# Normalising every other node block on VectorE beside the last source stage of a four-layer graph network

## The chip, the cores and the metric

The kernel runs on one core of a Trainium2 chip. The metric is the device time of one execution in microseconds (us). Engines are named as in the profile: PE (TensorE, with PEld for its weight loads), DVE (VectorE), ACT (ScalarE), POOL (GpSimd) and SP (SyncE, which issues most transfers).

## The reference, cut to what matters

50,000 nodes of 128 features go through four graph layers over 12,500 edges. Each layer normalises its input, applies a relu, adds a product with a square weight and what the edges bring, and adds all of it to the input. All data is float32.

```python
h = jnp.maximum(_layernorm(x, axis=-1), 0.0)
x = x + _L2_gnn_ref(h, ...)      # third layer: h @ loop_w + h_bias + sums of modulated messages
h = jnp.maximum(_layernorm(x, axis=-1), 0.0)
x = x + _L3_gnn_ref(h, ...)      # fourth layer: h @ W_self.T + (sums of h[src]) @ W_neigh.T + biases
```

The third and the fourth layer are the kernel's last phase, the one that the change touches.

## The kernel before, in words

The program has three phases with a barrier between them; in the profile their buffers begin with `a_`, `b_` and `c_`. In the last phase most of the 50,000 nodes get nothing from an edge, so two kinds of work run side by side.

**Node work** is the stage `n` (class `LastNodes`). It takes 98 blocks of 512 nodes (128 partitions with four rows of 128 features each) through both layers in one go. The layers are numbered k = 0 and k = 1. For a block b and a layer k there are these steps: statistics on DVE (`bn_stats`, line 194, then small operations on lines 201 to 240, which run for two blocks at once), the root on ACT (line 224), the normalising on ACT (`apply`, line 246: four activations that compute relu(x * rstd + shift), one for each row of a partition), the turn on PE (four transposes into one bank, line 2181), the lift on ACT (a copy of the turned block from the bank into `c_n_hT`, line 2161), the product on PE (lines 2190 and 2192) and the addition to the input on DVE (line 2142). SP loads the blocks (line 2118) and stores the results (line 2125). The normalised block lies in `c_n_hn`, two buffers deep for each layer.

**Edge work** is a chain of stages: `f` (class `Film`, the messages of the third layer, 25 blocks), `d2` (the sums at the destinations), `s3` (the sources' messages of the fourth layer, 25 blocks, a `RowStage`), and `d3` (the fourth layer at the destinations, scattered into the output by POOL). `s3` has its own statistics (line 194), normalising (246), turn (615), lift (583), product (641) and a copy of its message from the bank (589). POOL fetches rows of it with four indirect transfers for each block (line 447). In `f`, POOL fetches with lines 1948 and 1957, DVE masks with line 1978, and PE multiplies with lines 2065 (`relate`) and 2075 (`films`).

**The order** on every engine comes from one list of places. Each stage has a place for each of its blocks and some more for the lags of its steps (`n` has 114, from 0 to 113), and every engine walks the list and, at a place p of a stage, issues those steps of the stage whose lag fits: a step with lag g works on block p - g. Engines run in order, so a step that waits holds up all that stands behind it on its engine. `woven` makes the list: it deals the 114 places of `n` out among the places of the edge stages, in shares that the numbers in `each` weigh.

```python
each = {"weights": 0, "f": 4, "totals4": 8, "d2": 3, "s3": 5, "totals5": 8, "d3": 5}
plan = woven(edge, len(places("n", st["n"])), "n", "totals5")
```

So before the change one node place follows nearly every place of `s3`, and places 76 to 113 of `n` stand behind the first place of `s3`. At a node place p, DVE adds (lags 15 and 8), takes statistics (lags 2 and 8), and finishes rstd and shift of earlier blocks; ACT lifts layer 1 (lag 13), normalises layer 0 (lag 5), lifts layer 0 (lag 6), normalises layer 1 (lag 11) and takes roots (lags 2 and 8). Since the small operations are done for two blocks at once, odd places carry `parts`, `spreads` and `variance` on DVE and the roots on ACT, and even places carry `inverse` and `shifts`.

Of the kernel before, what the change touches and what calls it, by code (L numbers as in the profile page):

```python
# [9 lines left out]
ALU = mybir.AluOpType  # L10
# [3 lines left out]
TPB = 4  # L14
# [2068 lines left out]
class LastNodes(Stage):  # L2083


    DX, D3, DY, DN, DH = 9, 7, 3, 2, 2

    def __init__(self, w, c, count, source, out, tail, banks):
        self.w, self.c, self.nc, self.count, self.source, self.out, self.tail = w, c, w.nc, count, source, out, tail
        self.xs = [w.ring("n_x2", self.DX), w.ring("n_x3", self.D3), w.ring("n_y", self.DY)]  # L2090
        self.depth = (self.DX, self.D3, self.DY)
        self.hn = [w.ring(f"n_hn{k}", self.DN) for k in range(2)]
        self.hT = [w.sb(f"n_hT{k}", [P, self.DH, BLK]) for k in range(2)]
        self.p_t, self.p_y = banks[0], banks[1:3]
        self.lns = [Moments(w, MomentTiles(w, f"n_ln{k}", 8), f"n_ln{k}", count, 2) for k in range(2)]
        self.loaded, self.stored = w.landing("n_loaded", self.DX), w.landing("n_stored", self.DY)
        self.norm_ready, self.turned, self.hT_ready, self.multiplied, self.x_ready = (
            [w.sem(f"n_{n}{k}") for k in range(2)] for n in ("norm", "turned", "hT", "mult", "x"))
        self.layers = (("loop_w", "h_bias"), ("W_self", "b_last"))
        self.last_lag = 16  # L2100

    def x(self, k, b):
# [26 lines left out]
    def vector(self, dve):  # L2129
        nc = self.nc  # L2130

        def statistics(k, b):
            self.ready(dve, k, b)
            self.lns[k].statistics(self.x(k, b), b)

        def add(k, b):
            dve.wait_ge(self.multiplied[k], b + 1)
            if k == 0 and b >= self.D3:
                dve.wait_ge(self.x_ready[1], b - self.D3 + 1)
            if k == 1 and b >= self.DY:  # L2140
                self.stored.wait(dve, b - self.DY)
            nc.vector.tensor_tensor(flat(self.x(k + 1, b)), self.p_y[k][:, :], flat(self.x(k, b)), ALU.add).then_inc(self.x_ready[k], 1)  # L2142

        at = (2, 8)
        order = [(8 + 7 * k, lambda b, k=k: add(k, b)) for k in (1, 0)]
        order += [(at[k], lambda b, k=k: statistics(k, b)) for k in range(2)]
        order += [(at[k], lambda b, k=k: self.lns[k].parts(dve, b)) for k in range(2)]
        order += [(at[k], lambda b, k=k: self.lns[k].spreads(dve, b)) for k in range(2)]
        order += [(at[k], lambda b, k=k: self.lns[k].variance(dve, b)) for k in range(2)]
        order += [(at[k] + 1, lambda b, k=k: self.lns[k].inverse(dve, b)) for k in range(2)]  # L2150
        order += [(at[k] + 1, lambda b, k=k: self.lns[k].shifts(dve, b)) for k in range(2)]
        return order

    def scalar(self, act):
        nc = self.nc

        def lift(k, b):
            act.wait_ge(self.turned[k], b + 1)
            if b >= self.DH:
                act.wait_ge(self.multiplied[k], b - self.DH + 1)  # L2160
            nc.scalar.activation(self.hT[k][:, b % self.DH], self.p_t[:, :], ACT.Copy).then_inc(self.hT_ready[k], 1)  # L2161

        def apply(k, b):
            self.ready(act, k, b)
            if b >= self.DN:
                act.wait_ge(self.turned[k], b - self.DN + 1)
            self.lns[k].apply(act, self.hn[k][:, b % self.DN], self.x(k, b), b).then_inc(self.norm_ready[k], 1)

        return [(13, lambda b: lift(1, b)), (5, lambda b: apply(0, b)), (6, lambda b: lift(0, b)), (11, lambda b: apply(1, b)),
                (2, lambda b: self.lns[0].deviation(act, b)), (8, lambda b: self.lns[1].deviation(act, b))]  # L2170

    def tensor(self, pe):
        nc, c = self.nc, self.c

        def turn(k, b):
            pe.wait_ge(self.norm_ready[k], b + 1)
            for other in range(2):
                if self.turns[other]:
                    pe.wait_ge(self.hT_ready[other], self.turns[other])
            for t in range(TPB):  # L2180
                last = nc.tensor.transpose(self.p_t[:, t * P:(t + 1) * P], self.hn[k][:, b % self.DN, t], c.ident[:, :])  # L2181
            last.then_inc(self.turned[k], 1)
            self.turns[k] = b + 1

        def multiply(k, b):
            weight, bias = self.layers[k]
            pe.wait_ge(self.hT_ready[k], b + 1)
            if b >= 1:
                pe.wait_ge(self.x_ready[k], b)
            nc.tensor.matmul(self.p_y[k][:, :], c.unit_rows[:, :], c.bias[bias], start=True, stop=False)  # L2190
            for t in range(TPB):
                last = nc.tensor.matmul(self.p_y[k][:, t * P:(t + 1) * P], self.hT[k][:, b % self.DH, t * P:(t + 1) * P],  # L2192
                                        c.weights[weight][:, :], start=False, stop=t == TPB - 1)
            last.then_inc(self.multiplied[k], 1)

        self.turns = [0, 0]
        return [(6, lambda b: turn(0, b)), (7, lambda b: multiply(0, b)), (14, lambda b: multiply(1, b)), (12, lambda b: turn(1, b))]
# [78 lines left out]
def woven(edge, nodes, name, until):  # L2276


    plan, done, due, total, fixed = [], 0, 0.0, 0.0, 0.0
    for stage, count, each, share in edge:  # L2280
        if share is None:
            total += count * each
        else:
            fixed += count * share
        if stage == until:
            break
    for stage, count, each, share in edge:
        for i in range(count):
            due += share if share is not None else each / total * (nodes - fixed)
            upto = min(int(due + 0.001), nodes)  # L2290
            plan += [(name, n) for n in range(done, upto)]
            done = max(done, upto)
            plan.append((stage, i))
    return plan + [(name, n) for n in range(done, nodes)]


# [137 lines left out]
def third_phase(nc, c, args, dram, out):  # L2434
    with Bench(nc, "c") as w:
        names = ("w_rel", "w_film", "loop_w", "W_neigh", "W_self")
        c.weights_in(w, names)
        p_f = w.ps("p_f", (P, 2 * BLK))
        p_t, p_u, p_m, n_t, n_y0, n_y1 = (w.ps(n) for n in ("p_t", "p_u", "p_m", "n_t", "n_y0", "n_y1"))
        arena = w.sb("arena", [P, 39 * BLK])  # L2440
        film_room = Room(arena[:, :])
        regs, sums = {}, Totals.semaphores(w)
        E, D, N = c.tiles // TPB, c.side_tiles // TPB, c.node_blocks
        W, B = {n: t[:, :] for n, t in c.weights.items()}, c.bias
        st = {}
        st["weights"] = LoadWeights(w, c, args, names)
        st["f"] = Film(w, film_room, c, E, dram.n_x2, dram.d_x2[0:c.wide, :], dram.d_x2, dram.s_x3, dram.d_u, (p_t, p_u, p_m, p_f))
        e = EdgeBuffers(w, Room(arena[:, :]), p_t, p_u, p_m)
        st["totals4"] = Totals(w, c, sums, st["f"], p_u, regs)
        st["d2"] = RowStage(w, c, e, "d2", SIDE, D, before=st["f"], norm=False, extra=dram.d_u, sums=c.msg, out=dram.d_x3)  # L2450
        st["s3"] = RowStage(w, c, e, "s3", P, E, before=st["d2"], source=dram.s_x3, mend=(dram.d_x3, c.mend_at),
                            message=W["W_neigh"], message_out=c.msg)
        st["totals5"] = Totals(w, c, sums, st["s3"], p_u, regs)
        st["n"] = LastNodes(w, c, N, dram.n_x2, out, c.tail, (n_t, n_y0, n_y1))
        st["d3"] = RowStage(w, c, e, "d3", SIDE, D, before=st["s3"], source=dram.d_x3, extra=dram.d_x3, sums=c.msg,
                            update=W["W_self"], bias=B["b_last"], scatter=out, scatter_after=st["n"].finished)
        each = {"weights": 0, "f": 4, "totals4": 8, "d2": 3, "s3": 5, "totals5": 8, "d3": 5}
        edge = [(name, len(places(name, st[name])), each[name], None) for name in ("weights", "f", "totals4", "d2", "s3", "totals5", "d3")]
        plan = woven(edge, len(places("n", st["n"])), "n", "totals5")
        run_phase(w.block(), plan, st)  # L2460


# [87 lines left out]
```

## Time and profile before

| | us |
|---|---|
| three timed runs | 2803.38, 2810.9, 2811.94 (median 2810.9) |
| the profiled execution | 2804.73 |
| span of the profiled execution | 2803.0 |
| busy in the span: PE, DVE, ACT, POOL | 2307.9, 2197.2, 1748.6, 1238.8 |

The span is what the profile covers, and 1.73 us of the profiled execution lie around it. The last phase takes the span from about 1772 us to its end: `f` until about 2300, `d2` until about 2440, `s3` until about 2630, and `d3` behind it. Busy shares over the whole span say little, since each stage is held up by something else; it is the single stretches and the waits in them that are read further down. Positions in the span are given in us from its start.

### The profile page before, as it was taken

How to read it: one execution, taken by the hardware profiler on the slowest of the kernel's cores; microseconds unless marked ns; L12 is line 12 of the kernel's file. 1: busy time of each engine (PE TensorE's matmuls, PEld its weight loads, DVE VectorE, ACT ScalarE, POOL GpSimd, SP SyncE). 2: the span in 40 equal slices, each digit the busy share in tenths (PEclk: the TensorE clock that was granted, in tenths of full speed). 3: DMA queues.
4: the chain of work that ended last, by engine and by line, in shares of the span. 5: the costliest groups of instructions: out<-in, count | busy, mean ns of one | idle time of the engine just before them, and what ended most of it. 6: DMA issues, size and time to landing. Idle time of an engine off the chain costs nothing. (4 is left out here: it accounts for less than half of the span.)

```text
span 2803.0 us, 52096 instructions
## 1 busy us (share of the span) xinstructions
PE 2307.9 (82%) x14940; PEld 1874.9 (67%) x14940; DVE 2197.2 (78%) x8441; ACT 1748.6 (62%) x4440; POOL 1238.8 (44%) x1193
## 2 busy tenths in 40 slices
PE   5657777898899588999999999199999998877663
PEld 1246666777889456667777665188899997766653
DVE  9788878786687279998888999488888878887541
ACT  1156666785577477665555666265666668899741
POOL 7767777717600388321111222466444000265176
PEclk9878888998999799999999999599999999999887
DMA  4467558999999645554444443334444329854672
GB/s 119 128 194 205 179 150 263 300 271 274 279 281 297 198 146 173 167 160 134 135 139 136 132 151 120 118 112 128 135 127 141 110 90 284 248 165 135 176 197 71
DMA packets 626104, 488.23 MB, mean 174 GB/s; under 512 B 51242, under 2 KB 514597, under 8 KB 625812
## 3 DMA queue, kind: packets, MB, share of 16 engines
q1 hardware_dynamic: 593044, 453.29, 54.3%
q0 software_dynamic: 32768, 31.53, 4.7%
q8 instruction: 124, 2.03, 0.3%
q14 instruction: 168, 1.38, 0.2%
HBM read 291.59 MB, written 213.95 MB: 180 GB/s over the span
## 5 line engine op out<-in xcount | busy, mean ns | idle before, releaser
L234 POOL TENSOR_TENSOR b_g_ln_rstd<-b_g_ln_var,minus_half 128x4 f32<-128x4 f32 x126 | 155.0, 1230 | 490.3 <-DVE b_g_ln_var L218 490.3
L246 ACT ACTIVATE c_n_hn<-c_n_x,c_n_ln_shift,c_n_ln_rstd 128x128 f32<-128x128 f32 x784 | 326.6, 512 | 0.2 <-issue 0.2
L447 POOL DMA_INDIRECT c_arena<-d_x,at_src x100 | 99.9, 999 | 305.5 <-DMA c_arena<-s_x 279.9
L447 POOL DMA_INDIRECT b_e_x<-d_x,at_src x100 | 111.9, 1119 | 221.5 <-DMA b_e_x<-s_x 194.1
L1794 ACT ACTIVATE b_g_zn<-b_p_y,b_g_ln_rstd 128x128 f32<-128x128 f32 x504 | 144.1, 372 | 102.7 <-POOL b_g_ln_rstd L234 102.6
L1853 PE MATMUL b_p_y<-b_center,b_g_eT 128*128 128x128 f32 x1008 | 198.8, 279 | 7.5 <-DVE b_g_eT L1691 7.5
L1854 PE MATMUL b_p_y<-b_center,b_g_nT 128*128 128x128 f32 x1008 | 195.7, 276 | 0.0
L2181 PE MATMUL c_n_t<-ident,c_n_hn 128*128 128x128 f32 x784 | 120.5, 277 | 91.0 <-ACT c_n_hn L246 46.4
L2075 PE MATMUL c_p_f<-c_w_w_film,c_arena 128*128 128x256 f32 x800 | 176.8, 379 | 0.0
L1853 PEld LDWEIGHTS b_p_y<-b_center,b_g_eT 128*128 128x128 f32 x1008 | 152.6, 190 | 33.6 <-DVE b_g_eT L1691 30.0
L1775 ACT ACTIVATE b_g_zT<-b_p_z,g_all 128x512 f32<-128x512 f32 x126 | 85.2, 676 | 142.4 <-PE b_p_z L1837 74.5
L194 DVE BATCH_NORM_STATS2 c_n_ln_stats<-c_n_x 128x6 f32<-128x128 f32 x784 | 160.8, 277 | 11.6 <-DMA c_n_x<-n_x 11.4
L2161 ACT ACTIVATE c_n_hT<-c_n_t 128x512 f32<-128x512 f32 x196 | 120.4, 614 | 78.2 <-PE c_n_t L2181 78.2
L246 ACT ACTIVATE a_n_hn<-a_n_x,a_n_ln_shift,a_n_ln_rstd 128x128 f32<-128x128 f32 x392 | 160.4, 483 | 6.5 <-DVE a_n_ln_shift L240 6.5
L2075 PEld LDWEIGHTS c_p_f<-c_w_w_film,c_arena 128*128 128x128 f32 x800 | 150.1, 190 | 19.4
L246 ACT ACTIVATE a_n_h<-a_n_y,a_n_ln_shift,a_n_ln_rstd 128x128 f32<-128x128 f32 x392 | 160.4, 483 | 0.0
L2181 PEld LDWEIGHTS c_n_t<-ident,c_n_hn 128*128 128x128 f32 x784 | 90.2, 142 | 100.4 <-issue 97.1
L1978 DVE SCALAR_TENSOR_TENSOR c_arena<-c_arena 128x512 f32<-128x512 int32 x200 | 125.0, 687 | 40.9 <-ACT c_arena L2011 39.9
L1854 PEld LDWEIGHTS b_p_y<-b_center,b_g_nT 128*128 128x128 f32 x1008 | 152.5, 190 | 0.0
L1948 POOL DMA_INDIRECT c_arena<-n_x,src_row x100 | 108.7, 1087 | 97.9 <-DVE c_arena L1986 60.2
L458 POOL DMA_INDIRECT out<-c_arena,write_at x112 | 105.6, 942 | 104.1 <-DVE c_arena L508 71.2
L1957 POOL DMA_INDIRECT c_arena<-d_x,at_src x100 | 107.3, 1073 | 99.3 <-DMA c_arena<-n_x,src_row 76.4
(283 smaller groups left out, 7505.1 us busy)
## 6 DMA issues: line engine op xcount, KB each, us to landing
n_x<-a_n_y SPq DMA_DIRECT2D x98, 256.0 KB, 4.4
n_h<-a_n_h SPq DMA_DIRECT2D x98, 256.0 KB, 4.5
b_g_h<-n_h SPq DMA_DIRECT2D x98, 256.0 KB, 2.9
b_g_x<-n_x SPq DMA_DIRECT2D x98, 256.0 KB, 3.6
n_x<-b_g_y SPq DMA_DIRECT2D x98, 256.0 KB, 2.0
c_n_x<-n_x SPq DMA_DIRECT2D x98, 256.0 KB, 3.4
a_n_x<-in_x SPq DMA_DIRECT2D x97, 256.0 KB, 4.5
out<-c_n_y SPq DMA_DIRECT2D x97, 256.0 KB
```

The costliest lines, as they stand in the source:

```text
L194: last = self.nc.vector.bn_stats(self.m.stats[0:self.rows, b % self.depth, t], x[:, t])
L234: self.nc.gpsimd.tensor_tensor(self.part(self.m.rstd, b)[:, 0], self.part(self.m.var, b)[:, 0], minus_half[0:self.rows, :], ALU.pow).then_ ...
L246: last = self.nc.scalar.activation(out[:, t], x[:, t], ACT.Relu, bias=self.column(self.m.shift, b, t), scale=self.column(self.m.rstd, b, t))
L447: nc.gpsimd.indirect_dma_start(out=self.x(b)[:, t], out_offset=None, in_=table, in_offset=bass.IndirectOffsetOnAxis(ap=column(b * TPB + t) ...
L1794: last = nc.scalar.activation(self.zn[0:n, i % self.GD, t], self.p_y[i % 2][0:n, t * P:(t + 1) * P], ACT.Copy, scale=self.ln.m.rstd[0:n, i ...
L1853: nc.tensor.matmul(to, self.eT[:, i % self.ED, part], c.center[:, :], start=True, stop=False)
L1854: last = nc.tensor.matmul(to, self.nT[:, i % self.ND, part], c.center[:, :], start=False, stop=True)
L1948: nc.gpsimd.indirect_dma_start(out=self.xs[:, b % self.DX, t], out_offset=None, in_=self.table, in_offset=bass.IndirectOffsetOnAxis(ap=c.s ...
L1978: last = nc.vector.scalar_tensor_tensor(self.hm[k][:, q], self.rel[:, b % self.DR], float(q), self.hT[k][:, b % self.DH], ALU.is_equal, AL ...
L2075: last = nc.tensor.matmul(self.p_f[:, t * 2 * P:(t + 1) * 2 * P], self.hm[1][:, q, t * P:(t + 1) * P], c.weights["w_film"][:, q * 2 * P:(q ...
L2161: nc.scalar.activation(self.hT[k][:, b % self.DH], self.p_t[:, :], ACT.Copy).then_inc(self.hT_ready[k], 1)
L2181: last = nc.tensor.transpose(self.p_t[:, t * P:(t + 1) * P], self.hn[k][:, b % self.DN, t], c.ident[:, :])
```

## The change

The change has three parts.

In `LastNodes`, blocks in the set `on_dve` are normalised in layer 1 by DVE: four `tensor_scalar` instructions that compute x * rstd + shift, without a relu, at lag 11, as the last of the node steps of that place. ACT skips these blocks. PE's turn waits for the semaphore of whichever engine did the block.

The relu moves to the lift: ACT's copy from the bank to `c_n_hT` becomes a relu, for both layers and all blocks. On blocks that ACT has normalised it changes nothing.

The list of places begins in another way. The first four places of `f` have three node places among them, then come the loads of the weights, then four more node places, and only then the fifth place of `f`; seven node places instead of four stand ahead of it. The other 107 are dealt out as before. Places 77 to 113 of `n` now stand behind the first place of `s3`, one fewer than before. `on_dve` holds the blocks whose lag 11 falls on an odd place in that stretch: the 16 even blocks from 66 to 96, at the odd places 77 to 107.

```diff
+        self.by_dve = [w.sem(f"n_by_dve{k}") for k in range(2)]
+        self.on_dve = set()
...
+        def apply(k, b):
+            if (k, b) in self.on_dve:
+                if b >= self.DN:
+                    dve.wait_ge(self.turned[k], b - self.DN + 1)
+                self.lns[k].shift_ready.wait(dve, self.lns[k].nth(b))
+                x, out = self.x(k, b), self.hn[k][:, b % self.DN]
+                for t in range(TPB):
+                    last = nc.vector.tensor_scalar(out[:, t], x[:, t], self.lns[k].column(self.lns[k].m.rstd, b, t),
+                                                   self.lns[k].column(self.lns[k].m.shift, b, t), ALU.mult, ALU.add)
+                last.then_inc(self.by_dve[k], 1)
...
-        return order
+        return order + [(5 + 6 * k, lambda b, k=k: apply(k, b)) for k in range(2)]
...
-            nc.scalar.activation(self.hT[k][:, b % self.DH], self.p_t[:, :], ACT.Copy).then_inc(self.hT_ready[k], 1)
+            nc.scalar.activation(self.hT[k][:, b % self.DH], self.p_t[:, :], ACT.Relu).then_inc(self.hT_ready[k], 1)
 
         def apply(k, b):
+            if (k, b) in self.on_dve:
+                return
...
-            pe.wait_ge(self.norm_ready[k], b + 1)
+            apart = sum((k, n) in self.on_dve for n in range(b + 1))
+            if (k, b) in self.on_dve:
+                pe.wait_ge(self.by_dve[k], apart)
+            else:
+                pe.wait_ge(self.norm_ready[k], b + 1 - apart)
...
-            plan.append((stage, i))
+            plan.append((stage, at.setdefault(stage, 0)))
+            at[stage] += 1
...
-        each = {"weights": 0, "f": 4, "totals4": 8, "d2": 3, "s3": 5, "totals5": 8, "d3": 5}
-        edge = [(name, len(places(name, st[name])), each[name], None) for name in ("weights", "f", "totals4", "d2", "s3", "totals5", "d3")]
+        each = {"f": 4, "totals4": 8, "d2": 3, "s3": 5, "totals5": 8, "d3": 5}
+        edge = [("f", 4, None, 0.75), ("weights", 1, None, 0), ("f", 1, None, 4), ("f", len(places("f", st["f"])) - 5, each["f"], None)]
+        edge += [(name, len(places(name, st[name])), each[name], None) for name in ("totals4", "d2", "s3", "totals5", "d3")]
         plan = woven(edge, len(places("n", st["n"])), "n", "totals5")
+        stretch = [i for name, i in plan[plan.index(("s3", 0)):plan.index(("totals5", 0))] if name == "n"]
+        st["n"].on_dve = {(1, i - 11) for i in stretch if i % 2 == 1 and 0 <= i - 11 < N}
```

How the order of the instructions moves is seen at three places. Line numbers in rows of the change are those of its own file, in which the node stage lies 14 to 20 lines further down.

ACT at an odd node place and the place of `s3` behind it, before:

```order
L2161 ACTIVATE c_n_hT<-c_n_t 128x512
L246 ACTIVATE c_n_hn<-c_n_x,c_n_ln_shift,c_n_ln_rstd 128x128 x4
L2161 ACTIVATE c_n_hT<-c_n_t 128x512
L246 ACTIVATE c_n_hn<-c_n_x,c_n_ln_shift,c_n_ln_rstd 128x128 x4
L224 ACTIVATE c_n_ln_root<-c_n_ln_var 128x8 x2
L583 ACTIVATE c_arena<-c_p_t 128x512
L589 ACTIVATE c_arena<-c_p_m 128x512
L246 ACTIVATE c_arena<-c_arena,c_e_ln_shift,c_e_ln_rstd 128x128 x4
L224 ACTIVATE c_e_ln_root<-c_e_ln_var 128x4
```

The same with the change:

```order
L2175 ACTIVATE c_n_hT<-c_n_t 128x512
L246 ACTIVATE c_n_hn<-c_n_x,c_n_ln_shift,c_n_ln_rstd 128x128 x4
L2175 ACTIVATE c_n_hT<-c_n_t 128x512
L224 ACTIVATE c_n_ln_root<-c_n_ln_var 128x8 x2
L583 ACTIVATE c_arena<-c_p_t 128x512
L589 ACTIVATE c_arena<-c_p_m 128x512
L246 ACTIVATE c_arena<-c_arena,c_e_ln_shift,c_e_ln_rstd 128x128 x4
L224 ACTIVATE c_e_ln_root<-c_e_ln_var 128x4
```

One of the three groups of four activations is gone; what stands behind it has moved up.

DVE at an odd node place of that stretch, from the end of the node steps to the first steps of `s3`, with the change:

```order
L211 SCALAR_TENSOR_TENSOR c_n_ln_spread<-c_n_ln_diff 128x8 x2
L218 SCALAR_TENSOR_TENSOR c_n_ln_var<-c_n_ln_square,c_n_ln_spread 128x8 x2
L2146 TENSOR_SCALAR c_n_hn<-c_n_x,c_n_ln_rstd,c_n_ln_shift 128x128 x4
L229 RECIPROCAL c_e_ln_rstd<-c_e_ln_root 128x4
L194 BN_STATS c_e_ln_stats<-c_arena 128x6 x4
L240 SCALAR_TENSOR_TENSOR c_e_ln_shift<-c_e_ln_twice,c_e_ln_rstd 128x4
```

The third row is new; without it the rows are those of before. It stands behind the node's variance and ahead of the steps of `s3`.

PE at the start of the last phase up to its first `relate`, before:

```order
L2318 UNCONDITIONAL_BRANCH
L2181 MATMUL c_n_t<-ident,c_n_hn 128x128 x4
L2044 MATMUL c_p_t<-ident,c_arena 128x128 x4
L2181 MATMUL c_n_t<-ident,c_n_hn 128x128 x4
L2190 MATMUL c_n_y<-bias_h_bias,unit_rows 128x512
L2192 MATMUL c_n_y<-c_w_loop_w,c_n_hT 128x128 x4
L2044 MATMUL c_p_t<-ident,c_arena 128x128 x4
L2181 MATMUL c_n_t<-ident,c_n_hn 128x128 x4
L2190 MATMUL c_n_y<-bias_h_bias,unit_rows 128x512
L2192 MATMUL c_n_y<-c_w_loop_w,c_n_hT 128x128 x4
L2065 MATMUL c_p_m<-c_w_w_rel,c_arena 128x128 x16
```

The last rows up to it with the change:

```order
L2201 MATMUL c_n_t<-ident,c_n_hn 128x128 x4
L2210 MATMUL c_n_y<-bias_h_bias,unit_rows 128x512
L2212 MATMUL c_n_y<-c_w_loop_w,c_n_hT 128x128 x4
L2044 MATMUL c_p_t<-ident,c_arena 128x128 x4
L2201 MATMUL c_n_t<-ident,c_n_hn 128x128 x4
L2210 MATMUL c_n_y<-bias_h_bias,unit_rows 128x512
L2212 MATMUL c_n_y<-c_w_loop_w,c_n_hT 128x128 x4
L2044 MATMUL c_p_t<-ident,c_arena 128x128 x4
L2065 MATMUL c_p_m<-c_w_w_rel,c_arena 128x128 x16
```

Before, a node turn and a node product stand right ahead of the first `relate`; with the change the last thing ahead of it is the turn of `f` itself. Ahead of it stand three node turns and two node products before, and five turns and four products with the change.

## Rows read from the trace of the kernel before

**Rows 1.** Busy time by stretch: length, PE, PEld, DVE, ACT, POOL, PE clock, DMA, GB/s.

```profile
1900.00:2300.00 400.00, 392.57 (x2765) 364.66 (x2764) 340.02 (x1255) 257.34 (x658) 138.37 (x124) 1.00 0.42 124
2340.00:2440.00 100.00, 87.26 (x699) 79.28 (x697) 83.67 (x353) 81.65 (x209) 7.13 (x8) 1.00 0.97 279
2440.00:2480.00 40.00, 28.34 (x211) 25.61 (x212) 36.55 (x198) 38.74 (x108) 29.23 (x30) 0.96 0.56 159
2480.00:2600.00 120.00, 85.36 (x678) 77.37 (x676) 90.12 (x483) 119.92 (x320) 63.50 (x64) 1.00 0.50 146
2640.00:2803.00 163.00, 89.96 (x588) 79.30 (x588) 58.30 (x308) 59.24 (x163) 105.56 (x112) 0.78 0.55 149
```

**Rows 2.** Waits from 2480 to 2600: total us, times, longest us.

```profile
DVE c_n_y L2142 <- PE c_n_y L2192: 25.2, 17, 1.8
```

**Rows 3.** ACT's timeline over an odd and an even place: start, us.

```profile
2505.08 0.68 ACT L2161 ACTIVATE c_n_hT<-c_n_t 128x512 f32<-128x512 f32 x1
...
2507.58 1.74 ACT L246 ACTIVATE c_n_hn<-c_n_x,c_n_ln_shift,c_n_ln_rstd 128x128 f32<-128x128 f32 x4
2509.12 0.39 ACT L224 ACTIVATE c_n_ln_root<-c_n_ln_var 128x8 f32<-128x8 f32 x2
...
2511.91 0.68 ACT L2161 ACTIVATE c_n_hT<-c_n_t 128x512 f32<-128x512 f32 x1
...
2518.53 0.69 ACT L2161 ACTIVATE c_n_hT<-c_n_t 128x512 f32<-128x512 f32 x1
```

**Rows 4.** ACT's timeline, a node place with no place of s3 behind it.

```profile
2467.83 0.61 ACT L2161 ACTIVATE c_n_hT<-c_n_t 128x512 f32<-128x512 f32 x1
...
2472.05 0.61 ACT L2161 ACTIVATE c_n_hT<-c_n_t 128x512 f32<-128x512 f32 x1
```

**Rows 5.** DVE's timeline over an odd and an even place; idle before in brackets.

```profile
2502.14 0.69 DVE L2142 TENSOR_TENSOR c_n_y<-c_n_y,c_n_x 128x512 f32<-128x512 f32 x1 [1.71 <-PE c_n_y L2192]
...
2507.49 0.16 DVE L218 SCALAR_TENSOR_TENSOR c_e_ln_var<-c_e_ln_square,c_e_ln_spread 128x4 f32<-128x4 f32 x1
2508.78 0.69 DVE L2142 TENSOR_TENSOR c_n_y<-c_n_y,c_n_x 128x512 f32<-128x512 f32 x1 [1.13 <-PE c_n_y L2192]
...
2513.67 0.16 DVE L218 SCALAR_TENSOR_TENSOR c_e_ln_var<-c_e_ln_square,c_e_ln_spread 128x4 f32<-128x4 f32 x1
```

**Rows 6.** DVE's timeline, two places early in s3.

```profile
2444.44 0.69 DVE L2142 TENSOR_TENSOR c_n_y<-c_n_y,c_n_x 128x512 f32<-128x512 f32 x1
...
2454.86 0.69 DVE L2142 TENSOR_TENSOR c_n_y<-c_n_y,c_n_x 128x512 f32<-128x512 f32 x1
```

**Rows 7.** DVE's timeline in the first phase, other tensor_scalar instructions.

```profile
4.27 0.20 DVE L1017 TENSOR_SCALAR a_e_msg<-a_src_columns 128x100 int32<-128x100 int32 x1
4.39 0.20 DVE L1018 TENSOR_SCALAR a_e_msg<-a_src_columns 128x100 int32<-128x100 int32 x1
...
33.44 2.29 DVE L1170 TENSOR_SCALAR a_e_xr<-a_count_row,a_part 128x512 bf16<-128x512 f16 x8
```

**Rows 8.** Lines 1170 and 1143 in the first phase: shortest/median/longest in ns, first to last start.

```profile
L1170 DVE TENSOR_SCALAR a_e_xr<-a_count_row,a_part x200: 332/341/576, 7.8 to 115.4; 128x512 bf16<-128x512 f16 x100
...
L1143 POOL DMA_INDIRECT a_e_x<-in_x,src_row x100: 994/1000/2126, 5.3 to 143.2; - x100
```

**Rows 9.** The same of line 447 from 2440 to 2620.

```profile
L447 POOL DMA_INDIRECT c_arena<-d_x,at_src x93: 993/1000/1012, 2439.9 to 2580.5; - x93
```

**Rows 10.** The chain that ended last, up to the first relate: start, us.

```profile
1820.18 2.50 DVE c_arena L1978 x4
...
1824.49 0.61 DVE c_n_x L2142
...
1827.53 3.86 PE c_p_m L2065 x32
```

**Rows 11.** Groups of the last phase: count, busy us, mean ns.

```profile
L2161 ACT ACTIVATE c_n_hT<-c_n_t 128x512 f32<-128x512 f32 x196 | 120.4, 614 | 78.2 <-PE c_n_t L2181 78.2
...
L2029 ACT ACTIVATE c_arena<-c_arena 128x512 f32<-128x512 f32 x25 | 15.6, 624 | 0.0
```

More of the change, by code:

```diff
@@ L2276, in woven @@
 def woven(edge, nodes, name, until):
-    plan, done, due, total, fixed = [], 0, 0.0, 0.0, 0.0
+    plan, done, due, total, fixed, at = [], 0, 0.0, 0.0, 0.0, {}
     for stage, count, each, share in edge:
```

## The prediction

> **What bounds the kernel now.** I read the busy time by stretch first, because the stages of the last phase have different limits. In `f` PE is busy for 392.57 of 400 us; in `d2` the transfers are, at a share of 0.97; in `d3` it is POOL's scatter, 105.56 of 163 us and in order [rows 1]. `s3` has two parts. From 2480 to 2600 ACT is busy for 119.92 of 120 us, DVE for 90.12, PE for 85.36. From 2440 to 2480 two engines are nearly full: ACT with 38.74 and DVE with 36.55 of 40 us [rows 1]. The waits say the same of the second part: DVE's largest wait there is for PE's node product, 25.2 us in 17 times [rows 2], and PE in turn stands behind ACT, which waits for nothing.
>
> The timelines give the pace. ACT takes 6.83 us for an odd place (2505.08 to 2511.91) and 6.62 for an even one (to 2518.53), so 13.45 for the two [rows 3]. DVE starts its place 3.70 us after ACT has started the one before (2505.08 to 2508.78) and works from 2502.14 to 2507.65 on an odd place, 5.51 us, and from 2508.78 to 2513.83 on an even one, 5.05 us; before each it waits, 1.71 and 1.13 us [rows 3, 5]. So DVE has 10.56 us of work in ACT's 13.45.
>
> **The change part by part.** *Four activations leave ACT at each odd place.* They take 1.54 us (2507.58 to the next start at 2509.12) [rows 3]. Of the 16 moved blocks nine fall into 2480 to 2600, since 120 / 13.45 = 8.9. ACT would need 119.92 - 9 x 1.54 = 106.1 us there.
>
> *Four tensor_scalar come to DVE at these places.* No row of before has this form (float32, 128 columns, two column operands). The low bound is the spacing of two with constants on 100 columns, 0.12 us [rows 7], so 0.5 us for four. The nearest row above is line 1170, with one column operand on 512 columns of 16 bits: eight in 2.29 us with the last one lasting 0.34, so (2.29 - 0.34) / 7 = 0.28 apart [rows 7, 8], and 1.1 us for four. The high bound is its longest instance, 0.576 us [rows 8], as if nothing overlapped: 2.3 us. I take 1.1, since a column operand is what the new form shares with line 1170. The Trainium skill, "VectorE: DVE Perf Modes", section on the TRN2 errata, has 58 cycles and half a cycle for each column at 0.96 GHz for such an instruction; by that four take an estimated 0.5 us, and the sum below stays the same, as ACT stays the longer.
>
> With 1.1 us DVE needs 90.12 + 9 x 1.1 = 100.0 us, less than ACT's 106.1. I also walk one pair of places. ACT takes 6.83 - 1.54 = 5.29 and 6.62, in all 11.91. DVE takes 6.61 and 5.05, in all 11.66, and may start a place 3.70 us behind ACT's start of the one before. Let ACT start the odd place at 0: DVE started it at 3.70 - 6.62 = -2.92, ends it at 3.69, and may start the even one at 3.70; it ends that at 8.75 and may start the next at 5.29 + 3.70 = 8.99. So DVE's idle time goes almost to nothing and ACT still sets the pace. On DVE the steps of `s3` now stand behind the new ones, 1.1 us later; their variance is due on ACT at the end of its place, about 5.1, and DVE has it at 3.7. PE's turn of the moved block comes one place later, so it has the time. PE's 85.36 us fit into 106. The new instructions wait for PE's turn two blocks earlier, which stands in the place before and is done by the time DVE gets there. **Term: -13.8 us.**
>
> *From 2440 to 2480* DVE already runs place after place with no wait, two in 10.42 us (2444.44 to 2454.86) [rows 6], and it gets three such blocks: 36.55 + 3 x 1.1 = 39.9 of 40 us. ACT would be relieved, but DVE then takes its place. **Term: 0**, between -1 and +3 (for 2.3 us a block: 43.5). Of the other four blocks one lies before 2440 and the last ones behind 2600, where neither engine is full. **Term: 0.**
>
> *The relu in the lift.* It takes the place of a copy, so what counts is the difference. ACT's relu of 512 columns, line 2029, has a mean of 624 ns from SBUF, the copies 614 from the bank [rows 11]. I take 0. If 10 ns were added to some 45 lifts in full stretches, it would be 0.5 us; below nothing I see no reason for a gain.
>
> *One fewer node place behind the start of s3.* A node place with no `s3` behind it takes ACT 4.22 us (2467.83 to 2472.05) [rows 4], and ACT is what bounds there. **Term: -4.2 us**, down to -2 if it is taken from the drain behind 2600.
>
> *Three more node places ahead of the first blocks of f.* The start of the phase is set by POOL's gathers, which the change does not move. It moves five loads of weights behind three node loads and one load of `f` on SP's queue, and three node loads forward; all of them are out within about the same ten microseconds. The chain shows what held up the first `relate`: the masks ended at 1822.68 (1820.18 + 2.50), then came statistics and a node addition at 1824.49, for which a node product on PE waited that stands ahead of `relate`, which started at 1827.53 [rows 10]. With the change that product stands further forward. DVE has an addition and more statistics ahead of the masks, some 1 us. So `relate` could start at about 1823.7, 3.8 us sooner. But the third fetch and its statistics still stand ahead of the node addition that `films` then has to wait behind. I take half: **-2 us**, between -5 and +3. In `f` itself PE loses nothing: two node turns and two node products more are done before the first `relate`, and at the end of `f` the node work is one place further, which is two turns and two products more. The gain of this part therefore shows in `s3`, as the place fewer.
>
> The sum is -13.8 - 4.2 - 2 = -20.0 us on the profiled execution: 2804.7 - 20.0 = 2784.7 us. The four executions shown (the three timed and the profiled one) have a mean of 2807.7, 3.0 above the profiled one, and a median of 2810.9 for the timed three; I add those 3.0 and **forecast 2788 us**. A difference under 0.3%, 8.4 us, could not be told from no change with this kernel.
>
> **The rivals.**
>
> *DVE becomes the bound in all of s3.* For it: it has 0.01 and 0.24 us to spare in my walk. With 2.3 us a block it needs 90.12 + 20.7 = 110.8 of 120 us, and 3.5 more between 2440 and 2480: -9.1 + 3.5 - 4.2 - 2 = -11.8, so 2796 us. Against it: the nearest rows are far below 2.3. Another wait that takes over (a fetch of `s3`, PE's bank) would give about the same.
>
> *Slower: DVE and POOL hold each other up.* POOL issues four indirect transfers of 1.0 us for each block of `s3` [rows 9] and is busy for 63.50 of the 120 us [rows 1]. If each new DVE instruction had to wait until a running one of POOL's ends, a block would cost 4 x (0.28 + 1.0) = 5.1 us: DVE would need 90.12 + 45.9 = 136 us for 120, and 36.55 + 15.3 = 51.9 for 40. That is +16 + 12 - 6 = +22, 2830 us. It decides from (120 + 6 - 90.12) / 9, about 4 us a block. Against it: line 1170 ran beside POOL's gathers of line 1143 from 7.8 to 115.4 us, with a median of 341 ns, a longest of 576, and eight of them in 2.29 us; POOL's own longest was 2126 ns against a median of 1000 [rows 7, 8]. So if one gives way, it is POOL, and it has time: 4 x 1.0 us of a pace of 11.91 / 2 = 5.95. The Trainium skill, "SBUF — State Buffer", section "Who interferes with whom", states this rival as a rule: a tensor_scalar in a two-port mode and GpSimd share a port pair, and whoever comes second is blocked for the whole instruction of the other. By that rule DVE would pay up to the 5.1 us a block above; the trace shows a delay on POOL's side at most.
>
> *The first places go wrong.* Seven node loads ahead of the second load of `f`, and DVE's order with five blocks of node statistics ahead of the first ones of `f`, could hold up its start by 5 us instead of helping: -13.8 - 4.2 + 5 = -13, 2795 us.
>
> *The change does not do what it says.* The order shows 16 rows of four tensor_scalar on DVE and their groups gone from ACT, so this is left out.
>
> **How the numbers follow.** Forecast 0.60, DVE or another wait as the bound 0.22, the start going wrong 0.10, slower by the port 0.08. The forecast's own range is 2778 to 2794: the start's -5 to +3, the place's -4.2 to -2, the 0.5 us price, and the 6 us between the profiled execution and the median of the three. The range takes in the second and third case and leaves out the slower one: **2777 to 2803**. Faster by over 0.3% (below 2802.5): nearly all of the forecast, most of the second and third case, 0.80. Within 0.3%: 0.13. Slower: 0.07.
>
> **What would show it.** ACT's odd places behind 2480 should be 1.5 us shorter than its even ones, with ACT still busy for over 97% of the stretch, and DVE's wait for PE's product should shrink from 25.2 us to a few. The four new instructions should take 0.9 to 1.3 us. DVE idle and ACT idle at once in that stretch would mean a new wait. The first `relate` should start about 2 us sooner after the first gather of the phase. The forecast is wrong if ACT falls below 95% there, or if POOL's line 447 grows well beyond 1.0 us.

## The result and the profile after

The change takes 2795.2 us (median of six runs, 2793.8 to 2796.3) against 2809.9 us (six runs, 2803.4 to 2811.9): a ratio of 0.9951, 95% interval 0.9938 to 0.9964. The forecast was 2788 us, within 2777 to 2803. The profiled execution took 2796.3 us, its span is 2794.5 us. So the gain of 0.5% is clear of its interval, and small.

One thing has to be taken out before the two traces are laid side by side. The first gather of the last phase starts at 1773.3 us in the profile before and at 1780.0 us in the one after, behind phases in which every instruction is the same. Over the fourteen profiles of this study it starts anywhere from 1773.3 to 1781.2 us. So I measure from that gather to the end of the span: 1029.7 us before, 1014.5 us after, **15.2 us less**. The same kernel profiled a second time has 1013.7. This scale has scatter too: eight of the profiles have the same order of instructions up to the 25th `films`, and it starts 521.9 to 524.4 us after the gather in them. So only a difference of about 3 us or more is read from two profiles.

The busy times of two stretches that [rows 1] has, now of the kernel after (length, PE, PEld, DVE, ACT, POOL, PE clock, DMA, GB/s):

```profile
2440.00:2480.00 40.00, 25.79 (x193) 23.45 (x194) 37.30 (x192) 30.97 (x84) 30.56 (x32) 0.96 0.56 162
2480.00:2600.00 120.00, 95.57 (x755) 89.39 (x767) 109.82 (x577) 117.12 (x313) 68.88 (x69) 0.99 0.54 159
```

From 2480 to 2600 ACT is still nearly full (117.12 of 120 us, 98%), but DVE has gone from 90.12 to 109.82. From 2440 to 2480 ACT is no longer full, 30.97 where it had 38.74, while DVE stays at 37.30: there DVE is the only engine that is still nearly full. (The phase began 6.7 us later, so the windows hold slightly earlier work than before.)

ACT's timeline in the full stretch after, the starts of an even and an odd place (against [rows 3]):

```profile
2503.85 0.59 ACT L2175 ACTIVATE c_n_hT<-c_n_t 128x512 f32<-128x512 f32 x1
...
2510.47 0.60 ACT L2175 ACTIVATE c_n_hT<-c_n_t 128x512 f32<-128x512 f32 x1
...
2512.49 0.60 ACT L2175 ACTIVATE c_n_hT<-c_n_t 128x512 f32<-128x512 f32 x1
2512.96 0.32 ACT L224 ACTIVATE c_n_ln_root<-c_n_ln_var 128x8 f32<-128x8 f32 x2
...
2515.75 0.61 ACT L2175 ACTIVATE c_n_hT<-c_n_t 128x512 f32<-128x512 f32 x1
```

The even place takes 6.62 us, the odd one 5.28, in all 11.90; the working had 6.62 and 5.29. The second lift of the odd place is followed by the roots, with no `apply` between. The relu in the lift shows no cost: line 2175 has a mean of 593 ns over the same 196 lifts, the copy had 614 [rows 11].

DVE's timeline over the same places (against [rows 5]), and the group of line 2146 (shortest, median and longest in ns):

```profile
2503.10 0.69 DVE L2156 TENSOR_TENSOR c_n_y<-c_n_y,c_n_x 128x512 f32<-128x512 f32 x1
...
2511.86 1.29 DVE L2146 TENSOR_SCALAR c_n_hn<-c_n_x,c_n_ln_rstd,c_n_ln_shift 128x128 f32<-128x128 f32 x4
2512.90 0.26 DVE L229 RECIPROCAL c_e_ln_rstd<-c_e_ln_root 128x4 f32<-128x4 f32 x1
...
2514.49 0.69 DVE L2156 TENSOR_TENSOR c_n_y<-c_n_y,c_n_x 128x512 f32<-128x512 f32 x1
```

```profile
L2146 DVE TENSOR_SCALAR c_n_hn<-c_n_x,c_n_ln_rstd,c_n_ln_shift x64: 327/343/584, 2444.0 to 2608.5; 128x128 f32<-128x128 f32 x64
```

The four new instructions hold DVE for 1.04 us (2511.86 to 2512.90), where 1.1 was taken, and DVE, which does not wait there, needs 11.39 us for the two places (2503.10 to 2514.49), half a us less than ACT. DVE's wait for PE in the stretch has shrunk accordingly, from 25.2 us in 17 times [rows 2]:

```profile
DVE c_n_y L2156 <- PE c_n_y L2212: 5.9, 8, 1.7
```

Early in `s3` the same instructions meet a DVE that had little waiting to give. Four of the sixteen groups start before 2480. DVE's timeline there, starts of the places (against [rows 6]):

```profile
2455.57 0.69 DVE L2156 TENSOR_TENSOR c_n_y<-c_n_y,c_n_x 128x512 f32<-128x512 f32 x1
...
2467.76 0.69 DVE L2156 TENSOR_TENSOR c_n_y<-c_n_y,c_n_x 128x512 f32<-128x512 f32 x1
...
2479.21 0.69 DVE L2156 TENSOR_TENSOR c_n_y<-c_n_y,c_n_x 128x512 f32<-128x512 f32 x1
```

Two places take 12.19 and 11.45 us there (0.68 us of the first is a wait for PE), against 10.42 before. From the start of place 77 to that of place 85, which takes in the four groups, it is 44.7 us, against 40.9 before.

At the start of the phase, the first gather in the two kernels and PE's timeline after (idle before in brackets):

```profile
1773.30 1.07 POOL L1948 DMA_INDIRECT c_arena<-n_x,src_row  x1 [10.25 <-POOLq L53]
...
1779.97 1.07 POOL L1948 DMA_INDIRECT c_arena<-n_x,src_row  x1 [10.26 <-POOLq L53]
```

```profile
1829.72 3.84 PE L2065 MATMUL c_p_m<-c_w_w_rel,c_arena 128*128 128x128 f32 x32 [1.14 <-DVE c_arena L1978]
...
1838.63 0.38 PE L2210 MATMUL c_n_y<-bias_h_bias,unit_rows 128*128 128x512 bf16 x1 [3.08 <-DVE c_n_x L2156]
...
1839.97 8.51 PE L2075 MATMUL c_p_f<-c_w_w_film,c_arena 128*128 128x256 f32 x32
```

The first `relate` starts 49.8 us after the first gather (54.0 before), but PE then stands 3.08 us for a node addition, and the first `films` starts after 60.0 us (61.0). The 25th `films` even starts later: after 523.6 us, against 520.1.

### The profile page after: what moved, and what is told of

Read it like the earlier page. It is cut to its first block and busy times, and to the rows that moved or that the text cites. A ratio compares the mean times of both kernels' runs of the same rounds, so it can differ in the third digit from the quotient of the medians.

```text
span 2794.5 us, 51946 instructions
## 1 busy us (share of the span) xinstructions
PE 2306.2 (83%) x14790; PEld 1886.0 (67%) x14940; DVE 2213.4 (79%) x8505; ACT 1724.7 (62%) x4376; POOL 1239.8 (44%) x1193
## 5 line engine op out<-in xcount | busy, mean ns | idle before, releaser
L246 ACT ACTIVATE c_n_hn<-c_n_x,c_n_ln_shift,c_n_ln_rstd 128x128 f32<-128x128 f32 x720 | 295.9, 490 | 2.6 <-DVE c_n_ln_shift L240 2.6
L633 PE MATMUL a_e_p_y<-a_w_W,a_e_hT 128*112 128x128 f32 (+1 forms) x848 | 151.4, 294 | 2.9 <-DVE a_e_y L506 1.3
```

The source lines that it names most:

```text
L246: last = self.nc.scalar.activation(out[:, t], x[:, t], ACT.Relu, bias=self.column(self.m.shift, b, t), scale=self.column(self.m.rstd, b, t))
L633: last = nc.tensor.matmul(to, self.hT(b)[:, self.cols(t)], self.update, start=False, stop=t == TPB - 1)
```

## The experiments

The labelled ones were timed in five rounds, on several chips, each beside the kernel before; the ratio is to that. "From the gather" is the span less the start of the first gather of the last phase, in the profile; "films 25" is the start of the 25th `films` behind that gather. The kernel before has 1029.7 and 520.1. The last two columns are of one profile each.

| Kernel | median us | ratio, 95% interval | from the gather | films 25 |
|---|---|---|---|---|
| the change | 2795.2 | 0.9951 [0.9938, 0.9964] | 1014.5 | 523.6 |
| b1_change_again | 2796.9 | 0.9952 [0.9937, 0.9967] | 1013.7 | 522.0 |
| a1_dve_only | 2794.4 | 0.9948 [0.9934, 0.9962] | 1017.6 | 520.9 |
| a2_places_only | 2804.9 | 0.9989 [0.9978, 1.0000] | 1026.1 | 522.2 |
| a3_from_85 | 2791.3 | 0.9936 [0.9921, 0.9951] | 1010.1 | 522.1 |
| a4_every | 2794.4 | 0.9954 [0.9939, 0.9970] | 1017.2 | 521.9 |
| b2_from_85_old_places | 2794.7 | 0.9939 [0.9925, 0.9953] | 1014.1 | 520.4 |
| b3_loads_only | 2796.4 | 0.9951 [0.9938, 0.9964] | 1016.3 | 519.9 |
| b4_from_85_tail | 2791.7 | 0.9933 [0.9918, 0.9948] | 1009.9 | 522.3 |
| c1_three_of_five | 2792.0 | 0.9933 [0.9920, 0.9946] | 1009.0 | 522.1 |
| c2_one_extra_place | 2783.5 | 0.9900 [0.9884, 0.9916] | 1003.5 | 511.2 |
| c3_from_91 | 2799.0 | 0.9952 [0.9937, 0.9967] | 1018.0 | 524.4 |
| d1_left_out_even | 2801.7 | 0.9966 [0.9953, 0.9979] | 1021.1 | 529.0 |

**The two parts apart.** First the DVE part with the node places of before:

```diff
-        edge = [("f", 4, None, 0.75), ("weights", 1, None, 0), ("f", 1, None, 4), ...
+        edge = [(name, len(places(name, st[name])), each[name], None) for name in ("weights", "f", ...
```

> Every other node block beside s3 is normalised on DVE as in the change, with the relu in the lift, but the node places and the load of weights stand as in the kernel before. Theory: the saving is ACT's, 13.8 us between 2480 and 2600 (an odd place of 6.83 us becomes 5.29), so 2809.9 - 13.8 = 2796 us. Rival: the measured 14.7 us are shared, the node places that go first bring about half; then some 2802 us. The DVE pair of places without a wait should last 11.4 us, ACT's 11.9.

2794.4 us: the theory, by the medians; from the gather it gains 12.1 us. Then the places without the DVE part:

```diff
-        st["n"].on_dve = {(1, i - 11) for i in stretch if i % 2 == 1 and 0 <= i - 11 < N}
+        st["n"].on_dve = set()
```

> The node places and the weights go first as in the change and the lift has the relu, but no block is normalised on DVE. Theory: the first relate starts 4.5 us sooner after the first gather, films gives it back (the last films comes 3 to 4 us later after the first gather, as in the profile after), and s3 saves the one place that it has less, 4.2 us; so within 2 us of the kernel before, 2809.9. Rival, the prediction's terms: -2 at the start and -4.2 in s3, 2803.7 us. With a slower relu than copy (10 ns in 45 full lifts) half a us more.

2804.9 us, between theory and rival. From the gather it gains 3.6 us. `films` 25 starts 2.1 us later than before (521.9 to 524.4 in the eight profiles with this order, 520.1 to 520.9 in the three with the order of before), and from the first lift of `s3` to the last node addition it takes 159.0 us for 164.4, so the place that `s3` has less is worth 5.4. Whether the parts add up was asked with the change itself:

> The change as it is, once more, beside the next three on the same chip. Its two parts measured alone gave -14.9 and -4.4 us (0.9948 and 0.9989), in all -19.3, and together -14.1 to -14.7. Theory: the two parts add up, and the missing 5 us are scatter between the executions (the first gather of the last phase starts anywhere from 1773.3 to 1780.0 us in six profiles, behind instructions that are the same in all): then some 2791 to 2795 us, and 1014 to 1016 us from that gather to the end, as in the first profile. Rival: the parts disturb each other, and it stays at 2795 us while the next kernel is slower by what it lacks.

From the gather they do: -12.1 and -3.6 make -15.7, and the change has -15.2 and -16.0. Behind `films` 25 alone, -12.9 and -5.7 make -18.6, and the change has -18.7 and -17.9. The medians (-14.9, -4.4, and -14.7 and -15.4 together) are not at odds with that, given their intervals of 4 us each way.

**Which blocks are worth moving.** The blocks of the early stretch left on ACT:

```diff
-... for i in stretch if i % 2 == 1 and 0 <= i - 11 < N}
+... for i in stretch if i % 2 == 1 and i >= 85 and 0 <= i - 11 < N}
```

> The change, with DVE normalising only from node place 85 on, so that the four blocks from place 77 to 83, in the stretch where DVE had no idle time before, stay on ACT. Theory: there DVE was as full as ACT, so each block put on it cost as much as it gave, and leaving them on ACT changes little: 2795.2, or up to 3 us less if DVE was the fuller one. Rival: in the kernel with all 16 blocks ACT gets ahead in that stretch and uses the lead afterwards; then four blocks at 1.54 us are lost, 2801.4 us.

> DVE normalises every other block from node place 85 on, with the node places and the weights as in the kernel before. Theory: leaving the four blocks of the stretch with a full DVE on ACT is worth 3 to 4 us with either order of the places, and the order of the places 4.4 us: 2791.3 + 4.4 = 2795.7 us, within 2 us of the kernel with 16 blocks and the old places (2794.4). Rival: the order of the places brings nothing once DVE carries its blocks: 2791 us.

With the new places 1010.1 against 1014.5 and 1013.7, with the old ones 1014.1 against 1017.6: four blocks fewer on DVE make it 3.5 to 4.4 us shorter (behind `films` 25 alone 2.9 to 3.7), about the 1 us that each takes there. So DVE was the fuller engine in that stretch, and the rival (a lead of ACT that is used later, 2801.4 us) falls with 2791.3. b2's median equals a1's, but the kernel before, timed beside each, had 2812.3 with b2 and 2809.3 with a1; b2's ratio is the lower one, though within the intervals. Three further blocks left out, with `i >= 91`:

> The change, with DVE normalising every other block from place 91 on: three blocks fewer than from 85. Theory: from 85 to 89 ACT sets the pace, a place of 6.83 us becoming 5.3, and each block left there costs ACT's 1.54 us less what DVE waited for anyway: +4 us against the kernel from 85 on, 1014 us from the gather. Rival: DVE is still the fuller one until about place 90, as it was from 77 to 83, where each block that was left out gained 1 us; then 1010 us or less.

1018.0: 7.9 us more than from 85 on, where the theory had 4. Of it 2.3 stand ahead of `films` 25 (524.4), where the two kernels have the same order of instructions, and are scatter. From the first lift of `s3` to the last node addition it is 148.0 us against 143.3, 4.7 for three blocks, or 1.6 each where ACT had 1.54. The border is at place 85 or near it, where the pace of [rows 3] begins. Then more blocks on DVE: every one of the stretch, one more in five from 85 on, or every one only at the end:

```diff
-... if i % 2 == 1 and 0 <= i - 11 < N}
+... if 0 <= i - 11 < N}
```

> The change, with every node block beside s3 on DVE instead of every other. Theory: with one block a pair ACT sets the pace with 11.9 us and DVE could do 11.4; the second block costs DVE about 1.0 us and makes it the bound at 12.4 us a pair, so over 16 pairs some 8 us more than the change, 2803 us, with ACT waiting for PE and PE for DVE. Rival: DVE has room and ACT's 10.4 us a pair set the pace: 16 x 1.5 us less, 2771 us.

The pace is as the theory has it, the time is not (2803 expected). Busy time from 2480 to 2600 with every block on DVE:

```profile
2480.00:2600.00 120.00, 92.90 (x738) 84.97 (x747) 115.50 (x596) 100.61 (x263) 63.85 (x64) 1.00 0.52 154
```

DVE is full with 115.50 us, ACT has fallen to 100.61, and two places take 12.45 us on DVE. But the price is 3 us from the gather, not 8, and in the medians it does not show (2794.4 for 2795.2). Not all 16 pairs run at that pace: behind 2570 us they go by faster than in the change (10.9 us for 11.6).

```diff
+... if i % 5 in (0, 2, 4) and i >= 85 and 0 <= i - 11 < N}
```

> From node place 85 on, three of five blocks on DVE instead of one of two. ACT's pair of places takes 13.45 us less 1.54 a moved block, DVE's 10.42 and 1.0 more: at one block a pair ACT sets the pace with 11.9 us, at 1.2 both need 11.6. Theory: 0.3 us a pair less over some nine pairs, so 2.7 us less than the kernel from 85 on (1010.1 us from the first gather to the end): 1007.4, about 2789 us. Rival: the places are not alike any more, two moved blocks stand next to each other and PE waits for one engine while the other is ahead; then no gain or 1 to 2 us more, 1010 to 1012 us.

1009.0, 1.1 us less than from 85 on: between theory and rival, and too little to tell.

```diff
+... if (i % 2 == 1 and i >= 85 or i >= 104) and 0 <= i - 11 < N}
```

> DVE normalises every other block from place 85 to 103 and every block from 104 on. In the kernel with every block on DVE the places behind 2570 us went by in 10.9 us a pair against 11.6 with every other, and one of the last ones in 3.0 against 4.5. Theory: there DVE has room again because s3 thins out, so the last stretch is 2 to 3 us shorter than in the kernel from 85 on: 2788.5 us. Rival: the last scatter waits for the last node block's whole chain, whose length does not change: 2791.3 us.

1009.9 against 1010.1: the rival. A late place does take 3.0 us for 4.5, but the first scatter comes 858.4 us after the gather, against 858.7.

**The places at the start.** One and two node places ahead of the fifth place of `f` in place of four (the second with blocks from 85 on):

```diff
-        edge = [("f", 4, None, 0.75), ("weights", 1, None, 0), ("f", 1, None, 4), ...
+        edge = [("f", 4, None, 0.75), ("weights", 1, None, 0), ("f", 1, None, 1), ...
```

> The change with the weights behind the first places, but without the three extra node places ahead of the fifth place of f (1 in place of 4 there), so that the node work follows the table of before. Theory: the three places bring PE's node products forward into the first three blocks of f, where films waits for the node addition, so films 25 should come back to 520 to 521 us after the first gather (with the change 522 to 524), while s3 has its place more again (-4.2 lost): 2795 + 4.2 - 2 = 2797 us. Rival: it is the weights' place on the queue that moves the first relate (54 to 50 us after the gather); then relate stays at 50 here and the time is that of the change.

The first `relate` is back at 53.8 us and films 25 at 519.9: the three places move both, not the weights. 1016.3 us from the gather, 1.3 less than a1, is within what two profiles differ by.

> From place 85 on, with one extra node place ahead of the fifth place of f instead of three. Theory: each extra place brings node products of PE forward into the first blocks of f, and frees s3 by its share later; three extra are worth 4.0 us from the gather on (1014.1 to 1010.1), none with the weights moved 1.3, so one extra lies between, 1011 to 1013 us, some 2793 us. Rival: the early relate comes from the first of the three places alone and the other two only lengthen films; then films 25 falls back to 520 us after the gather and the kernel ends at 1008 us, some 2789 us.

Both are wrong: 1003.5 us, and films 25 at 511.2, some 9 us sooner than any expected. Part of what it is shows in the intervals of `films`. In most of them there are two node places, and they last 20.2 to 20.5 us. One place of `f` in about six carries no node place, and the interval with it lasts 16.6 to 16.7 us in some cases and 18.6 to 18.7 in others. In c2 the shares come out so that the empty one of six is always an odd place of `f` (5, 11, 17 ... 59), and every such interval in the middle lasts 16.6 or 16.7 us. With a share of 2.3 for 2 it is always an even one (6, 12, 18 ... 60):

```diff
-        ... ("f", 1, None, 2), ...
+        ... ("f", 1, None, 2.3), ...
```

> As the kernel with one extra place, from 85 on, but with a share of 2.3 in place of 2 at that one place of f. Of the six places of f that carry five node places, the one that carries none is then always an even one (6, 12, 18 ... 60); with 2 it was always an odd one (5, 11, 17 ... 59). Theory: an odd one makes films come 16.7 us after the films before instead of 20.3, an even one only 18.65, since ACT's lift then stands behind a wait for DVE's variance and PE's turn waits for the lift. Seven such intervals at 2.0 us: films 25 at 511 + 14 = 525 us after the first gather, and some 1012 to 1016 us to the end, 2793 to 2797 us. Rival: what helped was the lighter start (one extra node place instead of three ahead of the fifth place of f); then films 25 comes at 511 to 513 us here too, and the time stays at 2783 to 2786 us.

Films 25 comes at 529.0, 17.8 us behind c2, and all six such intervals in the middle last 18.6 or 18.7 us. PE's timeline of d1 at one of them, with `films` at both of its ends, ACT's beside it, and PE's waits from 1880 to 2290:

```profile
1898.02 7.07 PE L2075 MATMUL c_p_f<-c_w_w_film,c_arena 128*128 128x256 f32 x32
...
1913.05 0.63 PE L2201 MATMUL c_n_t<-ident,c_n_hn 128*128 128x128 f32 x4 [1.29 <-ACT c_n_hT L2175]
1914.01 0.38 PE L2210 MATMUL c_n_y<-bias_h_bias,unit_rows 128*128 128x512 bf16 x1 [0.34 <-DVE c_n_x L2156]
...
1916.66 7.07 PE L2075 MATMUL c_p_f<-c_w_w_film,c_arena 128*128 128x256 f32 x32
```

```profile
1912.21 0.20 ACT L224 ACTIVATE c_f_ln_root<-c_f_ln_var 128x4 f32<-128x4 f32 x1 [3.41 <-DVE c_f_ln_var L218]
1912.32 0.58 ACT L2175 ACTIVATE c_n_hT<-c_n_t 128x512 f32<-128x512 f32 x1
```

```profile
PE c_n_t L2201 <- ACT c_n_hT L2175: 7.9, 6, 1.3
```

In order on ACT, the lift stands behind the root of `f`, which waits for DVE; PE's node turn waits for the lift that frees its bank. From 1880 to 2290 PE has this wait six times in d1 (1.3 us each, of the 2 us), never in c2, and three times each in the kernel before and in the change (one of those before lies in an interval with no empty place). Behind an odd empty place the lift is late as well, but `films` hides it: in c2 one such lift starts at 1892.57, while PE is busy with `films` and what follows from 1887.27 on, and the node turn at 1895.73 waits for nothing.

The empty places are not all of it. Of d1's 17.8 us, 12.4 lie behind the fourth `films`, which is about what six intervals at 2 us make. The other 5.4 lie ahead of it, and there the two kernels differ in more than the spots: by the fourth `films` PE has done 14 node turns and 11 node products in d1, 12 and 9 in c2. So the rival of the lighter start keeps a part. Against the kernel before, c2 gains 8.9 us up to films 25, 4.2 of them behind the fourth `films`, where the kernel before has two of the dear intervals; the 4.7 ahead of it, with as many node turns and products done, have no shown cause. Open too are the 5 us by which d1's end missed its range.

## Why the prediction came out as it did

The range held and the sign was right; the forecast was 7 us too low. The measured 2795.2 us lies just outside the forecast's own range (2778 to 2794), and on the times that two rivals gave (2796 with DVE as the bound in all of `s3`, 2795 with a start that goes wrong). So the time alone does not say which mechanism was right; the experiments do, and some of each rival came. By the terms, from the gather:

| Term | forecast | measured |
|---|---|---|
| blocks in ACT's full stretch and behind it | -13.8 | -15.6 (b2 against before) |
| blocks early in `s3` | 0 | +3.5 to +4.4; behind films 25 alone +2.9 to +3.7 (a1 against b2, the change against a3) |
| one place fewer in `s3` | -4.2 | -5.4 (a2) |
| start and `f`, up to films 25 | -2 | +2.1 (a2), +3.5 and +1.9 (the change) |

- **The main term** was right in mechanism and nearly in size: ACT sets the pace with 11.90 us (forecast 11.91), the new instructions cost 1.04 us (1.1), DVE keeps half a us. In the size there is some luck: the term had nine blocks at 1.54 us, and it was twelve at 1.3 (b2). The rival in which DVE bounds all of `s3` is what a4 builds; the change comes to it only early in `s3`.
- **The early stretch was mis-sized**, and that is the first step that failed. The row of two places without a wait, 10.42 us [rows 6], said that DVE could take nothing more. The working set it aside because 36.55 + 3.3 us still fit into a window of 40. It also counted three blocks there, and they are four. The idle time that was there was hardly used. From the start of place 77 to that of place 85 DVE's busy time grew from 37.3 to 41.5 us, four times 1.04, while its idle time shrank only from 3.5 to 3.2: two waits for PE, of 1.58 and 0.59 us, gave way to three of 0.6 to 0.7. So the stretch became 3.8 us longer.
- **The start is the second.** "In `f` itself PE loses nothing" was wrong. Ahead of the first `relate` PE does two node turns and two products more, as said; but by the fourth `films` it has done four and four more, and it is still so at films 25. Two turns and two products at 0.44 and 1.1 us (start to next start) are about the 3 us that the time from the first `films` to the 25th is longer. The first `relate` came 4.2 us sooner, where about 2 was expected. The wait for the node addition was foreseen and came, 3.08 us. That the place of the empty spots in `f` counts for 2 us each was not seen at all; the change happens to have three of the dear intervals (18.6 or 18.7 us), the kernel before two.
- **The base:** 3.0 us were added to pass from the profile to the median. The profiled execution after lies 1.0 above its median. The scatter of the first gather is larger than that correction. Of the 7.2 us that the forecast missed by, 4.8 are the terms (-20.0 against -15.2); the base accounts for about 2, as the sum started from 2807.7 us for the kernel before, and six runs have 2809.9.
- **POOL and DVE** show no delay of the size that the slower rival needed (about 4 us a block). POOL's line 447 after (ns):

```profile
L447 POOL DMA_INDIRECT c_arena<-d_x,at_src x100: 992/997/1074, 2439.5 to 2582.3; - x100
```

None of its 100 instructions lasted over 1.07 us, and none of the 64 new ones over 0.584, while POOL was busy for 68.88 of 120 us. A block's four took 1.04 us. The Trainium skill, "SBUF — State Buffer", section "Who interferes with whom", has a DVE instruction with one SBUF input contend with GpSimd only in a two-port mode; no run shows in which mode the new instructions ran, so the rule is neither borne out nor refuted here.

## What to carry to other kernels

Ask of each moved block which engine is full at its own place: the same kind of block gave 1.3 to 1.6 us where ACT was full and cost about 1 us where DVE was, some 40 us earlier. The idle share of a window misled on that here; the pace of the places told it. Work that was moved ahead of a full stage still cost 2 to 3 us there, since more of it fell on the stage's first blocks too. Where an order is spread by shares, look at which spots stay empty: moving one share from 2 to 2.3 cost 18 us, some 12 of them at such spots, and with blocks from place 85 on and a share of 2 the kernel is 1.0% faster than before, twice what the change gains.

## What the runs showed of the chip

The new form of tensor_scalar (float32, 128 columns, two column operands) repeats every 0.26 us. By the Trainium skill, "VectorE: DVE Perf Modes", section on the TRN2 errata, four would take an estimated 0.5 us at half a cycle for each column; the trace has 1.04, and that decides. The starts of the last phase scatter by 8 us behind the same instructions (1773.3 to 1781.2 us); what in the first two phases does it was not tried.
